# A two-layer decoder on eight cores: order of queue work in the loads, the first and the last cross attention

## The edit

Six places change the order of work. No arithmetic is added or taken away.

- The load of `early` is issued after the first half of X has landed.
- GpSimd takes the context's power earlier, and adds the bias to the second half of X only after VectorE's 13th maximum.
- VectorE takes the maxima of unit 8 ahead of two low parts of expert weights.
- VectorE normalises the first quarter of rows ahead of adding and measuring the second.
- In the last cross attention the first head's scores start on the high parts and wait for low parts pass by pass, in another order of passes.
- There, the last pair's queries (TensorE, ScalarE) and the last two low parts of queries (VectorE) come after scores, exponentials and scalings of the first two heads.

```diff
@@ SyncE
             sp.dma_start(X[:, TB:2 * TB, :], a["x"][:, TB:NT, :]).then_inc(l_x[1], 16)
+            sp.wait_ge(l_x[0], 16)
             sp.dma_start(early[:, :], a["early"]).then_inc(l_early, 16)
             sp.wait_ge(l_early, 16)
-            sp.wait_ge(l_x[0], 16)
             sp.wait_ge(l_x[1], 16)
@@ GpSimd
             small()
+            rsqrt(cmv[:, 3:4], cmv[:, 2:3], ctx_ve, 1, ctx_rs)
+            pool.wait_ge(s_used, 13)
             bias_x(1)
...
-            rsqrt(cmv[:, 3:4], cmv[:, 2:3], ctx_ve, 1, ctx_rs)
@@ ScalarE
             keys_in(B(2), P, SEQ, TB)
-            for n in range(1, 4):
-                queries_in(n)
+            queries_in(1)
+            queries_in(2)
...
             exp1(0)
             exp1(1)
+            queries_in(3)
@@ TensorE
+PASSES1 = ((0, 0), (1, 0), (0, 1))
...
-            for n in range(1, 4):
-                queries1(n)
+            queries1(1)
+            queries1(2)
 
             def scores1(h):
-                pe.wait_ge(qk_low, h // 2 + 1)
+                if h >= 2:
+                    pe.wait_ge(qk_low, h // 2 + 1)
...
                 if h == 0:
-                    pe.wait_ge(kv_low, 3)
-                for p, (x, m) in enumerate(PASSES):
+                    pe.wait_ge(kv_high, 3)
+                    pe.wait_ge(qk_high, 1)
+                for p, (x, m) in enumerate(PASSES1):
+                    if h == 0 and p == 1:
+                        pe.wait_ge(qk_low, 1)
+                    if h == 0 and p == 2:
+                        pe.wait_ge(kv_low, 3)
                     for k0, k1 in ((0, SEQ), (SEQ, KEYS)):
...
             scores1(0)
             scores1(1)
+            queries1(3)
             scores1(2)
-            pe.wait_ge(qk_low, 4)
             pe.wait_ge(kv_made, 1)
             for h in range(H1):
                 turn_p(h)
                 if 3 <= h + 2 < H1:
                     scores1(h + 2)
+                if h == 1:
+                    pe.wait_ge(qk_low, 4)
                 if h >= 1:
                     values1(h - 1)
@@ VectorE
             for h in range(HALF - 1):
+                max0(4 * h + 4)
                 if h == 1:
                     low_weights(0, 0)
                     low_weights(0, 1)
-                max0(4 * h + 4)
...
             variances2(0)
+            normal2(0)
             add_out0(1)
             variances2(1)
-            normal2(0)
             normal2(1)
...
-            for n in range(1, 4):
-                low_queries(n)
+            low_queries(1)
...
             max1(0)
             max1(1)
             scale_p(0)
+            low_queries(2)
             scale_p(1)
+            low_queries(3)
             for h in range(H1):
                 copy_pc(h)
```

## What the kernel has to compute

```python
x = x + L0_attn(layernorm(x))          # decayed linear attention, 16 heads
x = x + L0_xattn(layernorm(x), ctx)    # 16 heads of 8, 77 context rows
x = x + L0_ffn(layernorm(x))           # 8 experts, the best 2 of each row
x = x + L1_attn(layernorm(x))          # EMA, gates, values of the other batch row
x = x + L1_xattn(ctx, layernorm(x))    # the last cross attention, below
x = x + L1_ffn(layernorm(x))           # ternary weights, 8-bit rows

def L1_xattn(x, latents):              # 8 heads of 64
    xn, ln = layernorm(x) * ln_m_w + ln_m_b, layernorm(latents) * ln_l_w + ln_l_b
    q = ln @ Wq
    k, v = split(concatenate([xn, ln]) @ Wkv)        # 77 + 512 keys
    attn = softmax(q * 64 ** -0.5 @ k.T)             # per head
    return (attn @ v) @ Wout
```

## The kernel as it stood

| what | value |
| --- | --- |
| time, median of 3 runs | 168.89 us (168.27 to 168.94) |
| time of the profiled execution | 168.24 us |
| its span, slowest core (all: 163.7 to 166.5) | 166.5 us |
| TensorE matmul busy | 152.4 us (92%) |
| VectorE busy | 128.9 us (77%) |
| ScalarE busy | 95.0 us (57%) |
| GpSimd busy | 29.3 us (18%) |
| load of `early`, issued at 1.63 us | 487 KB, 7.2 us from issue to landing |
| loads of the two halves of X, issued at 0.73 and 1.16 us | 256 KB each, 6.1 us (median) |
| bytes moved, slices 1 and 2 of 4.16 us | 94 and 189 GB/s |
| context keys from `early` (L808) on TensorE | begin at 11.59 us |
| negation of maxima (L1446) | 0.57 us at 36.55, 0.18 us at 44.58 |
| bias add on GpSimd (L439) | 1.27 us at 27.32 and 35.82 |
| turn of the second half (L997) | begins at 60.62 us |
| chain of waits | TensorE 56%, VectorE 25%, ScalarE 6%, issue 5%, DMA 4%, GpSimd 3% |

### Its profile

How to read it: one execution, slowest core, us unless ns; L and a number is a source line. 1 busy time by engine, 2 the same in 40 slices (tenths; PEclk the granted TensorE clock), 3 DMA queues, 4 the chain that set the end, 5 groups by cost and what they waited for, 6 DMA issues and landing times.

```text
span 166.5 us, 3530 instructions; the slowest of 8 cores (163.7 to 166.5 us)
## 1 busy us (share of the span) xinstructions
PE 152.4 (92%) x1303; PEld 103.7 (62%) x1308; DVE 128.9 (77%) x376; ACT 95.0 (57%) x218; POOL 29.3 (18%) x72
## 2 busy tenths in 40 slices
PE   6779999997999989999999999999997969999882
PEld 2235953544556645667776766757973648899781
DVE  0478799488697698996999998879999978774660
ACT  3179067553762554199876979486843564656021
POOL 3082366781000110030002000500003000000100
PEclk9999999999999999999999999999999999999999
DMA  4519995000000000000000000000000000000000
GB/s 94 189 63 269 315 357 218 4 4 0 4 0 4 0 4 0 0 2 0 4 0 0 4 2 0 0 4 2 0 0 0 0 4 0 0 0 4 0 2 16
DMA packets 1833, 6.53 MB, mean 39 GB/s; under 512 B 331, under 2 KB 664, under 8 KB 1432
## 3 DMA queue, kind: packets, MB, share of 16 engines
q1 hardware_dynamic: 1528, 6.15, 11.3%
q10 hardware_dynamic: 288, 0.16, 0.5%
HBM read 6.24 MB, written 0.07 MB: 38 GB/s over the span
## 4 chain that ended last, share of the span: by engine, by line
PE 56%; DVE 25%; ACT 6%; issue 5%; DMA 4%; POOL 3%; DVEq 0%; ACTq 0%
PE banks L1034 13%; PE banks L1049 9%; PE banks L1267 6%; PE banks L976 5%; DMA X<-in_x 4%; DVE mx L1434 3%; PE banks L946 3%; PE banks L1256 2%; PE banks L1249 2%; POOL rs L375 2%; PE banks L907 2%; PE banks L789 2%; DVE st L1323 2%; PE banks L794 1%; DVE X L1398 1%
## 5 line engine op out<-in xcount | busy, mean ns | idle before, releaser
L375 POOL TENSOR_TENSOR rs<-ve,half 128x2 f32<-128x2 f32 (+3 forms) x14 | 12.3, 882 | 121.9 <-DVE ve L1466 33.3
L794 PE MATMUL banks<-dense 128*128 128x512 bf16 (+1 forms) x79 | 23.0, 399 | 1.7 <-POOL dense L365 1.3
L1034 PE MATMUL banks<-xhl,uphl 128*128 128x512 f16 x96 | 23.3, 379 | 0.0
L1049 PEld LDWEIGHTS banks<-w_dn,hid 128*128 128x128 f32 x128 | 16.3, 191 | 3.6 <-issue 2.4
L641 ACT ACTIVATE turned<-banks,gate 128x128 f32<-128x128 f32 x60 | 17.2, 381 | 1.7 <-PE banks L1049 1.3
L1049 PE MATMUL banks<-w_dn,hid 128*128 128x128 f32 x128 | 17.2, 277 | 0.6 <-issue 0.3
L574 ACT ACTIVATE turned<-banks 103x1024 f32<-103x1024 f32 (+1 forms) x16 | 12.3, 809 | 9.4 <-PE banks L959 9.4
L1434 DVE TENSOR_REDUCE mx<-banks 128x8 f32<-128x616 f32 x16 | 12.6, 795 | 5.9 <-PE banks L907 5.9
L794 PEld LDWEIGHTS banks<-dense 128*128 128x128 bf16 x83 | 8.4, 111 | 9.8 <-issue 5.0
L1034 PEld LDWEIGHTS banks<-xhl,uphl 128*128 128x128 f16 x96 | 9.2, 98 | 8.1 <-issue 0.4
L1552 DVE SCALAR_TENSOR_TENSOR hid<-banks,queries 128x512 f32<-128x512 f32 x16 | 10.9, 684 | 1.8 <-ACT queries L630 1.8
(11 more groups left out here) (281 smaller groups left out, 311.9 us busy)
## 6 DMA issues: line engine op xcount, KB each, us to landing
bias<-in_rows SPq DMA_DIRECT2D x1, 1152.0 KB, 12.9
w_up<-in_up SPq DMA_DIRECT2D x1, 1024.0 KB, 10.3
w_heads<-in_heads SPq DMA_DIRECT2D x1, 1024.0 KB, 15.4
w_mid<-in_mid SPq DMA_DIRECT2D x1, 676.0 KB, 5.8
X<-in_x SPq DMA_DIRECT2D x2, 256.0 KB, 6.1
w_dn<-in_down SPq DMA_DIRECT2D x1, 512.0 KB, 11.2
w_ffn<-in_ffn SPq DMA_DIRECT2D x1, 512.0 KB, 13.5
early<-in_early SPq DMA_DIRECT2D x1, 487.0 KB, 7.2
```

Of the source, the lines that this page charges most:

```text
L375: pool.tensor_tensor(o, i, half[0:o.shape[0], 0:o.shape[1]], ALU.pow).then_inc(done, 1)
L794: mm(B(o)[:, 0:width], dense[:, 0:P], dense[:, 0:width], start=True, stop=True)
L1034: ins = mm(o, uphl[:, w, e, FE * s:FE * s + FE], xhl[:, x, SEQ * b:SEQ * b + SEQ], start=(p == 0), stop=(p == 2))
L1049: ins = mm(B(DOWN_BANK[n % 2])[:, P * i:P * i + P], hid[:, n % 2, P * i:P * i + P], w_dn[:, e, :], start=True, stop=True)
```

## On the chip

The kernel now needs 1.6% less time.

The changed kernel takes 165.97 us (median of 5 runs, 165.82 to 166.56) against 168.76 us for the kernel before, run beside it (168.27 to 168.94): 0.984 of it, with an interval of 0.981 to 0.987, or 2.79 us less.

A forecast was written before the change was run, and what follows sets the result against it. Time was taken as bound by one long chain, TensorE busy 92% of the span. Terms 0.6 + 0.9 + 0.1 + 0.25 = 1.85 us, so 168.9 - 1.85 = 167.0 us, range 165.9 to 168.3, 8 times in 10.

The forecast's parts named there:

- the two smallest terms: Turning the first half, 0.1 us, and the last cross attention, 0.25 us.
- Front: Load of X at the start: with `early` issued behind its first half, X lands sooner; 0.6 us taken.
- Later loads: Front: `early` itself lands later, but the context keys that read it ran only at 11.59 us; no loss counted.
- The rival: `early` lands after 11.6 us, context keys stall, later loads slip, VectorE slows; 169.6 us; chance of slower 0.05.
- Wait for the maxima: First cross attention: TensorE no longer waits for unit 8's maxima behind low weights; 0.9 us, 0.88 of it the wait.
- a small help: First cross attention: keeping GpSimd's bias add away from the negation (0.57 us beside it, 0.18 elsewhere) helps a little.
- Turn of the first half: Wait of 0.51 us goes, but second half's variances start about 0.3 later and its transpose waits instead; 0.1 us.
- Last cross attention: Two of three low parts leave the path before the first maximum; head 2's transposes had waited 0.23; 0.25 us.

## Looking back

### Why the prediction was right, and which of its terms were too small

The main cause of the 2.79 us is in the front. There the load of `early` no longer runs beside X, so X lands sooner on the core that gets it last. This is worth 1.05 us put into the kernel before by itself (167.71 against 168.76 us) and 1.36 us taken out of the changed kernel (167.33 against 165.97 us). About 0.7 us of it is the sooner landing, and 0.3 to 0.5 us a stretch of about 3.4 us at the lower granted clock, which TensorE mostly no longer goes through behind a late X. Both parts are estimates, worked out below. The rest is 0.88 us of waiting for maxima in the first cross attention, about 0.25 us at the turn of the first half of rows, and 0.29 us in the last cross attention. With 1.37 for the front they sum to the measured 2.79 us, but the 1.37 is only what the stages behind the front leave over; the 1.05 and the 1.36 measured with the load order alone and undone stand beside it.

**The forecast as a whole** was 167.0 us and faster; the result was 165.97, at the low edge of the range of 165.9 to 168.3. The sum was 1.85 us, and 0.94 us was missing: 0.77 in the front, the rest in the two smallest terms. So the number came out within the range, with the front's term less than half of what is left over for it.

**Front, forecast 0.6 us, measured 1.05 to 1.36.** The mechanism was right: bytes beside X slow X. With another 512 KB load put beside X and `early` still held back, the kernel took 167.31 us, and X came in at 7.00 us on the slowest core. The forecast read the landing from one core and left TensorE's clock out. The landing itself was sized about right; the clock was left out. The interval of the load order alone, 0.47 to 1.35 us less than before, holds the 0.6 too.

The landing first. The time is that of the slowest core, and the eight cores get X at very different times (a shift needs all of X; on core 4 before, it was the second half that came late, at 7.25 us):

| start of first statistics, us / VectorE's second shift, us | core 0 | 1 | 2 | 3 | 4 | 5 | 6 | 7 |
| --- | --- | --- | --- | --- | --- | --- | --- | --- |
| before: statistics | 6.59 | 3.74 | 6.46 | 3.81 | 3.79 | 3.67 | 6.24 | 4.00 |
| before: shift | 11.66 | 9.14 | 11.54 | 8.89 | 10.78 | 9.56 | 11.31 | 9.30 |
| before: span | 166.5 | 163.9 | 166.4 | 163.7 | 165.6 | 164.4 | 166.0 | 164.1 |
| after: statistics | 4.11 | 5.65 | 3.74 | 6.02 | 4.09 | 6.19 | 5.03 | 4.16 |
| after: shift | 9.19 | 10.72 | 9.18 | 11.10 | 9.17 | 11.27 | 10.11 | 9.23 |
| after: span | 162.6 | 164.2 | 162.6 | 164.5 | 162.6 | 164.7 | 163.6 | 162.7 |

Span minus shift is 154.7 to 154.9 us on all cores before and 153.4 to 153.5 after: in these two profiles all difference between cores is made in the front. The mean of the shift over the eight cores hardly moves (10.27 to 10.00 us). The latest core moves: 11.66 and 11.59 us in the profiles with `early` beside X, 12.07 with the other load there, and 10.73, 10.87, 11.13, 10.62 and 11.27 in the five with neither. From the mean of the first two to the mean of the five that is 0.7 us.

The clock next. In the changed kernel with `early` beside X again, cores 0 and 2 took 153.9 us behind the shift and the others 153.4 to 153.6. On core 2 TensorE was granted only 0.50 of its clock, its lower level, from about 11.2 to 14.6 us, with its second shift at 11.48; before the fall it had idled 1.76 us up to 8.19 and 1.09 us up to 10.09. That cost the core 0.5 us and the execution 0.3 us. The mean clock of such a core is 0.99, and the executions can be counted by it. With 0.5 MB beside X, the slowest core had 0.986 to 0.990 in 16 of 23 executions (11 of 15 of the kernel before); without, in 1 of 21, at 168.32 us the slowest of its kernel. Being late is not enough: cores with the shift at 11.27, 11.59 and 11.66 us kept the upper level, and one at 11.26 did not. What sets the fall off stays open, and no profile of the kernel before shows one; there the 0.99 is read from the executions alone.

In seven of the eight profiles one core of each pair of neighbours (0 and 1, 2 and 3, 4 and 5, 6 and 7) has its shift later than the other by 0.88 us or more; in the eighth, with the other load beside X, one pair is only 0.40 apart. The Trainium skill, HBM Reference, Specifications (TRN2), says that two cores of a domain share the bandwidth of their memory; the pairs here fit that, but no run used one core of a pair alone, so that this is the reason stays argued and not shown. The forecast put the lateness down to shared DMA engines, and no run separates those from shared memory.

**Later loads, forecast harmless.** `early` was issued at 6.18 us and had landed by 9.67, ahead of its first use at 11.03; it took 7.2 us beside X and now 3.5. The next loads started 0.8 us later (9.67 against 8.88), and with the new load order alone the stretch from the shift to the expert products did not grow (51.12 us against 51.20). The rival, 169.6 us because the context keys stall on a late `early`, did not come about.

**Wait for the maxima, forecast 0.88 of 0.9 us, measured 0.88.** The maxima of unit 8 no longer stand behind the low weights. TensorE's block behind the maxima starts 38.38 - 11.27 = 27.11 us behind VectorE's second shift instead of 39.65 - 11.66 = 27.99. The forecast gave the held-back bias add a small help. In the runs it gave none beside the new order: with the add put back beside the negation the ratio was 0.9842 against 0.9841, and the stretch from the shift to the expert products took 50.08 us in both. By itself it takes off 0.63: with the low weights first and the add held back, the wait was 0.25 us of the 0.88, because the negation took 0.18 us instead of 0.57. Two remedies aimed at one wait, and the new order alone was enough. The Trainium skill, SBUF — State Buffer, section "SBUF: two separate sides", says that VectorE and GpSimd share a pair of ports under an exclusive lock: whichever starts first, a GpSimd operation or a VectorE one that is in a two-port mode or has two SBUF inputs, holds it for the whole instruction, and the other waits. The trace agrees in time: GpSimd's add ran from 35.82 to 37.09 us before, and the slow negation beside it ended at 36.55 + 0.57 = 37.12. That this negation, with one SBUF input, ran in such a mode is not shown. The delayed add cost nothing at its new place (45.24 us, 1.27 long): the reciprocal, product and maxima beside it took 0.95, 0.29 and 0.79 us, as they did without it before.

**Turn of the first half, forecast 0.1 us, measured about 0.25.** That is 1.13 us from the shift to the expert products (51.20 to 50.07), less 0.88; averaged over the cores it is 0.21, and no run isolated it. VectorE normalises the first quarter of rows sooner here. The first turn no longer waits 0.51 us and the second waits 0.25, as reasoned, but the second half's rows came 0.19 us later and not 0.31 (58.45 - 11.27 = 47.18 us behind the shift, against 59.53 - 11.66 = 47.87 before less the 0.88 gained ahead of them).

**Last cross attention, forecast 0.25 us, measured 0.29.** With this part alone put back the stretch from the turn of keys to the end takes 38.84 us on average over the cores, as before, and 38.57 in the changed kernel, so it is worth 0.27; the time was 166.32 us, 0.35 above the changed kernel. The first maximum starts 3.62 us behind the turn of keys instead of 4.15, 0.53 sooner. Two low parts of 0.33 us each then stand in VectorE's way between the scalings, and head 2's maximum is only 0.24 sooner (7.63 against 7.87). From there TensorE is full and keeps that lead. The weight loads of head 2's transposes wait 0.49 us for VectorE now, against 0.23 before: TensorE gets there sooner and waits longer.

### What to carry to other kernels

When a kernel on several cores is timed by its slowest, read the front on every core before sizing a change of the loads: subtract a common mark from each span, and if the rest is equal, the first landing decides which core is slowest. If the rest is longer on single cores, look at their granted clock stretch by stretch, and count over all executions how often it is low: one profile can miss it. Keep bytes that are not needed yet off the first load, even at the price of issuing everything else later, as long as each later load still lands ahead of its use. A wait with two causes in a row can be removed through either, so two remedies do not add up; and work moved off the head of a chain is only free where the engine idles later.

### What the runs showed of the hardware that was not expected

- The first 256 KB, issued at 0.73 us on all cores, landed anywhere from 3.57 to 7.00 us. In 30 of 32 pairs of neighbours, over eight profiles, it landed on one core at least 0.87 us later than on the other, and which of the two it was changed between profiles.
- With 0.5 MB more beside X, the slowest core's TensorE had a mean granted clock of 0.986 to 0.990 in 16 of 23 executions, against 1 of 21 without. In the one profile that has it, the clock was at its lower level (0.50) for about 3.4 us from 11.2 us on, which cost 0.5 us.
- A load of 487 KB took 7.2 us beside 512 KB of X and 3.5 us (3.3 in another run) once the first half of X was in.
- A negation of 128x32 elements, fp32 to bf16, took 0.18 us alone and 0.53 to 0.57 us beside a GpSimd add on SBUF, while maxima, reciprocals and products that read PSUM beside the same add kept their 0.79, 0.95 and 0.29 us.
